# Fetching a tile's token rows ahead of the down weights, and splitting one shared product, in a mixture-of-experts kernel on one core

## The chip, the cores and the metric

The kernel runs on one core of one Trainium2 chip. A core has TensorE (PE, matrix products into PSUM), VectorE (DVE), ScalarE (ACT), GpSimd (POOL) and SyncE (SP, which only issues transfers here), each with its own instruction stream, and 16 DMA engines that all transfers share. The engines meet only at semaphores. The metric is the time of one execution on the device, in microseconds (us), as the median of several runs.

## The reference

Sixteen sequences of 64 tokens, 512 wide, go through four blocks, each added to its input: an attention over channels, a low-rank mixture, a cross attention, and a mixture of experts. The change lies in the last block. Cut to what matters:

```
x2 = layernorm(x).reshape(1024, 512)
gu_s = x2 @ shared_w_gate_up.T                      # 1024 x 1024
g_s, u_s = split(gu_s)
shared_out = silu(g_s) * u_s @ shared_w_down.T      # 1024 x 512
probs = softmax(x2 @ gate_w.T); topk_vals, topk_idx = top_k(probs, 2)
gu = einsum('th,eih->eti', x2, w_gate_up)           # 16 experts, 2 x 128 wide
g, u = split(gu)
out_e = einsum('eti,ehi->eth', silu(g) * u, w_down)
x = x + einsum('eth,te->th', out_e, combine) + shared_out
```

Only the two chosen experts of a token count, so the kernel computes those two.

## The kernel before, in words

The first 350 us are the three earlier blocks. Then the mixture of experts runs in this order: half of the shared part (`gate_up(0, q)` and `down(0, q)`), the slots, and the other half of the shared part (`gate_up(1, q)` and `down(1, q)`).

**Slots.** The 2048 pairs of a token and its expert are sorted by expert into tiles of 128 rows; there are 31 tiles (`SLOT_TILES`), each with one expert. GpSimd scatters the rows into the list `xs` in device memory (L542); the semaphore `dispatched` counts these transfers. Results go to the list `ys`, and GpSimd gathers them back by token at the end (L566).

**One slot step.** TensorE does in step n: the four transposes of the rows of tile n+1 (`turn_slots`, L1592); the gate and up products of tile n, twelve products of 256 columns because each fp32 operand is split into a high and a low part (L1258 to L1260); the transpose of the activated rows of tile n-1 (L1618, called the turn below); and the down product of tile n-2 (L1627). ScalarE does in the same step the high part of the turned rows of tile n+1 (SXh, L758), the tanh (TH in `Vs`, L780), the copy of the turned activations (AT, L785), the result of tile n-3 (L770), the high part of the gate and up weights of tile n+2 (`Wh`, L754) and the store of tile n-4 (L763). VectorE makes the low part of the rows (SXl) and the activation. GpSimd makes the low part `Wl` of the weights of tile n+2 (L551), after a tiny instruction (`tick`, L550) that takes the wait. `Wh` and `Wl` have two buffers, so the high part of tile n+2 can be written only when the products of tile n are done.

**SyncE in the slots.** For each tile s it reads the tile's expert number into a register (`value_load`, L385), fetches the tile's rows from `xs` (256 KB, L397) and the expert's down weights (256 KB, L400). Rows have four buffers, all in `CTX`; down weights have four, called `lora_in`, `lora_out`, `w1k` and `w1v` after what was in them earlier. The stream is in order. The rows of tile s wait until the rows of tile s-4 have been transposed (`r_xt`); the down weights of tile s wait for the down product of tile s-4 (`r_down`):

```
if s < SLOT_TILES:
    if s >= RAW:
        sp.wait_ge(r_xt, n(s - RAW + 1))
    ...
    sp.dma_start(slot_rows_in[:, r, :], slot_rows(io["xs"], n(s))).then_inc(ld_slots[r], 16)
if s >= RAW:
    sp.wait_ge(r_down, n(s - RAW + 1))
sp.dma_start(raw_dn(r), w[:, W_GU:W_COLS]).then_inc(ld_dn[r], 16)
```

So the rows of tile s+1 stand in the stream behind the wait for the down product of tile s-4. For s = 31 and 32 the same function fetches two chunks of shared weights (`late_gu`, 512 KB each, L391) in the place of rows.

**The end of the slots.** In step 31 TensorE first waits for the weights of shared chunk 0 and does `gate_up(1, 0)`: 12 products of 512 columns for the gate part and 12 for the up part. Then come the turn of tile 30, the down products of tiles 29 and 30, and `gate_up(1, 1)`. When the last results are stored, GpSimd gathers them (L566) and VectorE adds them to X (`add_routed`, L1131).

Of the kernel before, what the change touches and what calls it, by code (L numbers as in the profile page):

```python
# [33 lines left out]
PAIRS = BATCH * ROWS // P  # L34
# [5 lines left out]
EXPERTS, INTER, SHARED = 16, 128, 512  # L40
CHUNKS = SHARED // INTER
TOP_K = 2

SLOT_TILES = (TOP_K * BATCH * ROWS + EXPERTS * (P - 1)) // P
FILL = 4
FILLS = -(-SLOT_TILES // FILL)
W_GU = HC * 2 * INTER
# [4 lines left out]
def build(nc, io):  # L52
    with ExitStack() as ctx:
# [126 lines left out]
        RAW = 4  # L180
        slot_rows_in = CTX[:, RAW:2 * RAW, :]
        late_gu = [CTX[:, RAW + 2 * c:RAW + 2 * c + 2, :].rearrange("p a n -> p (a n)") for c in range(2)]
# [90 lines left out]
        def raw_dn(r):  # L273
            return raw_down[r]

        def slot_rows(list_, k):

            return list_[ds(k, 1)].rearrange("o p n -> (o p) n")

        def counter(base):  # L280

            return (lambda c: c) if base is None else (lambda c: RAW * base + c)
# [19 lines left out]
        WEIGHTS = SLOT_TILES + LATE  # L302
# [31 lines left out]
        @block.sync  # L334
        def _(sp):
            sp.dma_start(CTX[:, 0:1, :], ctx_rows[:, 0:1]).then_inc(ld_ctx[0], 16)
            for c in range(4):
                sp.dma_start(X[:, 2 * c:2 * c + 2, :], x_rows[:, 2 * c:2 * c + 2]).then_inc(ld_x[c], 16)
            sp.wait_ge(ld_wqk, 8 * 16)
            sp.wait_ge(ld_wv, 4 * 16)  # L340
            sp.dma_start(CTX[:, 1:, :], ctx_rows[:, 1:]).then_inc(ld_ctx[1], 16)
            sp.dma_start(lora_in[:, :, 0:P], io["lora_a"]).then_inc(ld_wb, 16)
            sp.dma_start(lora_in[:, :, P:P + LORAS], io["lora_r"]).then_inc(ld_wb, 16)
            sp.dma_start(lora_out[:, :], io["lora_b"]).then_inc(ld_wb, 16)
            sp.dma_start(br[:, :], io["br"].partition_broadcast(P)).then_inc(ld_wb, 16)
            sp.dma_start(w1q[:, :, :, :], io["w1q"]).then_inc(ld_wc, 16)
            sp.dma_start(w1k[:, :, :], io["w1k"]).then_inc(ld_wc, 16)
            sp.dma_start(w1v[:, :, :], io["w1v"]).then_inc(ld_wc, 16)
            sp.dma_start(w1o[:, :, :], io["w1o"]).then_inc(ld_wc, 16)
            sp.dma_start(gate_t[:, :, :], io["gate"]).then_inc(ld_wc, 16)  # L350
            for v in range(2):
                sp.dma_start(Wraw[:, v, :], io["w_all"][EXPERTS + v]).then_inc(ld_w[v], 16)

            sp.wait_ge(a_kps, PAIRS)
            sp.dma_start(CTXT[:, :, :], io["ctx_t"]).then_inc(ld_ctxt, 16)

            sp.wait_ge(zeroed, ZEROED)
            for r in range(FILLS):
                sp.dma_start(xs_fill[:, r], zeros[:, :].unsqueeze(1).broadcast_to([P, FILL, D])).then_inc(xs_filled, 16)

            def load_gu(first, last):
                for e in range(first, last):
                    sp.dma_start(GU[:, e, :], io["w_all"][e][:, 0:W_GU]).then_inc(ld_gu, 16)

            sp.wait_ge(c_wl, 1)
            load_gu(14, 16)
            sp.wait_ge(c_qps, PAIRS)
            load_gu(12, 14)
            sp.wait_ge(c_pt, UNITS * PAIRS)
            load_gu(0, 4)  # L370
            sp.wait_ge(c_pv, UNITS * PAIRS)
            load_gu(4, 8)
            sp.wait_ge(g_l, PAIRS)
            sp.wait_ge(g_cp, PAIRS)
            sp.wait_ge(g_lps, PAIRS)
            load_gu(8, 12)

            sp.wait_ge(g_chain, WEIGHED + ROUTE_STEPS)
            sp.wait_ge(d_wl, 2)

            def fetch(base, s):

                n, r = counter(base), s % RAW
                if s < SLOT_TILES:
                    e = sp.value_load(tile_expert[0:1, ds(n(s), 1)], min_val=0, max_val=EXPERTS - 1)  # L385
                    w = io["w_all"][ds(e, 1)].rearrange("o p n -> (o p) n")
                else:
                    w = io["w_all"][EXPERTS + 2 + s - SLOT_TILES]
                    sp.wait_ge(r_xt, s - 1)
                    c = s - SLOT_TILES  # L390
                    sp.dma_start(late_gu[c], w[:, 0:W_GU]).then_inc(ld_late[c], 16)  # L391
                if s < SLOT_TILES:
                    if s >= RAW:
                        sp.wait_ge(r_xt, n(s - RAW + 1))
                    if s == 0:
                        sp.wait_ge(dispatched, 16 * TOP_K * PAIRS)
                    sp.dma_start(slot_rows_in[:, r, :], slot_rows(io["xs"], n(s))).then_inc(ld_slots[r], 16)  # L397
                if s >= RAW:
                    sp.wait_ge(r_down, n(s - RAW + 1))
                sp.dma_start(raw_dn(r), w[:, W_GU:W_COLS]).then_inc(ld_dn[r], 16)  # L400

            for s in range(HEAD):
                fetch(None, s)
            with sp.Fori(0, LAPS) as i:
                for s in range(HEAD, HEAD + RAW):
                    fetch(i, s)
            for s in range(HEAD + RAW * LAPS, WEIGHTS):
                fetch(None, s)
            for t in range(PAIRS):
                sp.wait_ge(d_sum, t + 1)  # L410
                sp.dma_start(out_rows[:, t, :], X[:, t, :]).then_inc(d_out, 16)
            sp.wait_ge(d_out, 16 * PAIRS)
# [839 lines left out]
        def _(pe):  # L1252
# [282 lines left out]
                pe.matmul(bank(5)[:, 0:EXPERTS], all_ones[:, :], picked_sum[:, :], start=True, stop=True).then_inc(g_rank, 1)  # L1535


            def gate_up(k, q):
                v = (q + k) % 2
                if k:  # L1540
                    pe.wait_ge(r_wlg, SLOT_TILES + q % 2 + 1)
                else:
                    pe.wait_ge(d_wl, q % 2 + 1)
                if q >= 2:
                    pe.wait_ge(d_act, SHARED_UNITS * k + q - 1)
                tokens = slice(HALF_TILES * (q // 2), HALF_TILES * (q // 2 + 1))
                for part, done in enumerate((d_g, d_u)):
                    out = bank(2 * part + v).rearrange("p (a n) -> p a n", a=HALF_TILES)
                    for h in range(HC):
                        w = slice((2 * h + part) * INTER, (2 * h + part + 1) * INTER)  # L1550
                        last = three(out, Wh[:, v, w], Wl[:, v, w], XNTh[:, tokens, h, :], XNTl[:, tokens, h, :], h == 0,
                                     h == HC - 1)
                    last.then_inc(done, 1)

            def down(k, q):
                v = (q + k) % 2
# [39 lines left out]
            def slot_step(base, s):  # L1596
                n, v = counter(base), s % 2
                if s + 1 < SLOT_TILES:
                    turn_slots(base, s + 1)
                if s == SLOT_TILES:  # L1600
                    pe.wait_ge(r_at, SLOT_TILES - 1)
                    pe.wait_ge(r_act, SLOT_TILES - 1)
                    gate_up(1, 0)
                if s < SLOT_TILES:
                    pe.wait_ge(r_wlg, n(s + 1))
                    pe.wait_ge(r_xl, n(s + 1))
                    if s >= 2:
                        pe.wait_ge(r_act, n(s - 1))
                    for h in range(HC):
                        w = slice(h * 2 * INTER, (h + 1) * 2 * INTER)  # L1610
                        last = three(bank(v)[:, 0:2 * INTER], SXh[:, v, h, :], SXl[:, v, h, :], Wh[:, v, w], Wl[:, v, w],
                                     h == 0, h == HC - 1)
                    last.then_inc(r_gu, 1)
                if 1 <= s <= SLOT_TILES:
                    pe.wait_ge(r_act, n(s))
                    if s >= 3:
                        pe.wait_ge(r_at, n(s - 2))
                    pe.transpose(bank(3 - v)[:, 0:P], A2[:, 1 - v, :], ident[:, :]).then_inc(r_tr, 1)  # L1618
                if 2 <= s <= SLOT_TILES + 1:
                    r = (s - 2) % RAW  # L1620
                    pe.wait_ge(r_at, n(s - 1))
                    pe.wait_ge(ld_dn[r], laps(base, s - 2))
                    if s >= 4:
                        pe.wait_ge(r_y, n(s - 3))
                    else:
                        pe.wait_ge(d_y, HALF_TILES + s + 1)
                    pe.matmul(bank(6 + v), AT[:, v, :], raw_dn(r), start=True, stop=True).then_inc(r_down, 1)  # L1627

            turn_slots(None, 0)
            run_slots(pe, slot_step)  # L1630
            pe.wait_ge(r_at, SLOT_TILES)
            gate_up(1, 1)
            pe.wait_ge(r_y, SLOT_TILES)
            down(1, 0)
# [49 lines left out]
```

## Time and profile before

| what | value |
|---|---|
| median of 3 runs | 560.73 us (560.37 to 564.98) |
| the profiled execution's own time | 557.39 us |
| its span, first to last instruction | 555.7 us |
| TensorE busy, share of the span | 471.4 us, 85% |
| GpSimd, ScalarE, VectorE busy | 260.1, 251.6 and 341.7 us |
| mean granted TensorE clock | 0.966 of full speed |

The profile is of one execution. Its span leaves out 1.69 us that the execution's own time has around it. Busy shares are averages over blocks that have different limits; the slots take about a fifth of the span and have a limit of their own.

### The profile page before, as it was taken

The numbers are of one execution on the slowest core, as the hardware profiler recorded it, in microseconds if no ns is written. First come the engines' busy times: TensorE is split into PE (matmuls) and PEld (weight loads), VectorE is DVE, ScalarE is ACT, GpSimd is POOL, SyncE is SP. The second block draws the span as 40 slices with busy tenths as digits, with TensorE's granted clock in tenths as the row PEclk, the third lists the DMA queues.
The fourth block names the chain that finished last, engine by engine and source line by source line (L and its number), as shares of the span: only waits on it lengthen the run. The fifth ranks groups of instructions, "written<-read, shape, count | busy, mean of one in ns | idle before, by whom it ended". The sixth has DMA issues, their size and how long they took to land.

```text
span 555.7 us, 10609 instructions
## 1 busy us (share of the span) xinstructions
PE 471.4 (85%) x3463; PEld 360.9 (65%) x3463; DVE 341.7 (61%) x684; ACT 251.6 (45%) x539; POOL 260.1 (47%) x261
## 2 busy tenths in 40 slices
PE   0688999999978789999999958999777788888993
PEld 0456666666746578888888638878655556655772
DVE  4667767677586567787777957555432333335277
ACT  0465565665634344454344305203466676662310
POOL 3455554645571463123331206258567667664460
PEclk9799999999999999999999986799999999998997
DMA  6920000004950020000000170425566676774573
GB/s 191 367 97 2 1 0 0 1 1 155 405 199 0 1 77 2 1 0 0 0 0 16 61 302 2 151 112 192 173 189 218 201 214 213 215 219 158 171 224 135
DMA packets 29919, 64.80 MB, mean 117 GB/s; under 512 B 4672, under 2 KB 5184, under 8 KB 29504
## 3 DMA queue, kind: packets, MB, share of 16 engines
q1 hardware_dynamic: 21824, 47.77, 25.4%
q0 software_dynamic: 2560, 8.39, 4.6%
q10 hardware_dynamic: 5504, 8.23, 4.2%
q8 instruction: 18, 0.29, 0.2%
q14 instruction: 13, 0.11, 0.1%
HBM read 41.58 MB, written 22.81 MB: 116 GB/s over the span
## 4 chain that ended last, share of the span: by engine, by line
PE 47%; issue 15%; POOL 11%; DVE 9%; DMA 9%; ACT 4%; SPq 3%; POOLq 1%; DVEq 0%; ACTq 0%
PE banks L1258 7%; DMA CTX<-xs 7%; PE banks L1259 6%; PE banks L1260 6%; PE banks L1412 5%; POOL GU L475 4%; PE banks L1469 3%; POOL xs L542 3%; POOL GU L473 3%; PE banks L1627 3%; PE banks L1455 2%; PE banks L1592 2%; PE banks L1296 2%; PE banks L1308 1%; DMA X<-in_x 1%
## 5 line engine op out<-in xcount | busy, mean ns | idle before, releaser
L551 POOL TENSOR_TENSOR Wl<-GU,Wh 128x1024 fp32r<-128x1024 f32 x31 | 73.4, 2368 | 0.1
L601 ACT ACTIVATE GU<-banks,neg_max 128x512 f32<-128x512 f32 x64 | 43.4, 683 | 41.2 <-DVE neg_max L887 41.2
L473 POOL TENSOR_TENSOR GU<-GU,rsums 128x512 f32<-128x512 f32 x32 | 34.8, 1089 | 57.3 <-DVE rsums L892 57.3
L1196 DVE TENSOR_TENSOR SXl<-banks,SXh 128x512 fp32r<-128x512 f32 x31 | 21.4, 692 | 59.2 <-ACT SXh L758 59.2
L1258 PE MATMUL banks<-Wh,SXh 128*128 128x256 f32 (+1 forms) x156 | 51.1, 327 | 7.8 <-DVE SXl L1148 6.1
L512 POOL TENSOR_TENSOR XNTh<-KTh,block_mask 128x512 fp32r<-128x512 f32 x16 | 16.7, 1043 | 80.8 <-DVE KTl L980 80.8
L887 DVE TENSOR_REDUCE neg_max<-banks 128x1 f32<-128x512 f32 x64 | 41.0, 684 | 13.8 <-PE banks L1296 13.8
L1308 PE MATMUL banks<-ident,GU 128*128 128x128 f32 x256 | 39.3, 286 | 11.1 <-POOL GU L473 5.9
L1260 PE MATMUL banks<-Wh,SXl 128*128 128x256 f32 (+1 forms) x156 | 48.2, 309 | 0.0
L1259 PE MATMUL banks<-Wl,SXh 128*128 128x256 f32 (+1 forms) x156 | 48.1, 308 | 0.0
L689 ACT ACTIVATE GU<-banks 128x512 f32<-128x512 f32 x32 | 19.1, 596 | 55.2 <-PE banks L1455 55.2
L1308 PEld LDWEIGHTS banks<-ident,GU 128*128 128x128 f32 x256 | 28.0, 143 | 23.3 <-POOL GU L475 9.5
L1592 PEld LDWEIGHTS banks<-ident,CTX 128*128 128x128 f32 x124 | 13.3, 140 | 43.4 <-DMA CTX<-xs 38.2
L1592 PE MATMUL banks<-ident,CTX 128*128 128x128 f32 x124 | 20.0, 284 | 21.6 <-DMA CTX<-xs 21.4
L1258 PEld LDWEIGHTS banks<-Wh,SXh 128*128 128x128 f32 x156 | 29.9, 192 | 11.2 <-DVE SXl L1148 7.0
L1322 PE MATMUL banks<-GU,Vs 128*64 128x128 f32 x512 | 34.8, 279 | 0.0
L475 POOL TENSOR_TENSOR GU<-GU,rsums 128x512 f32<-128x512 f32 x32 | 33.4, 1044 | 0.0
L754 ACT ACTIVATE Wh<-GU 128x1024 fp32r x31 | 33.0, 1064 | 0.6 <-issue 0.6
L1033 DVE RECIPROCAL crec<-banks 128x128 f32<-128x128 f32 x32 | 30.4, 949 | 3.6 <-PE banks L1469 3.6
L1322 PEld LDWEIGHTS banks<-GU,Vs 128*64 128x64 f32 x512 | 27.3, 136 | 7.8 <-issue 7.0
L1260 PEld LDWEIGHTS banks<-Wh,SXl 128*128 128x128 f32 x156 | 29.9, 192 | 1.7
L1259 PEld LDWEIGHTS banks<-Wl,SXh 128*128 128x128 f32 x156 | 30.0, 192 | 1.5
(213 smaller groups left out, 1228.0 us busy)
## 6 DMA issues: line engine op xcount, KB each, us to landing
xs<-zeros SPq DMA_DIRECT2D x8, 1024.0 KB, 13.9
GU<-in_w_all SPq DMA_DIRECT2D x16, 512.0 KB, 5.2
CTX<-xs SPq DMA_DIRECT2D x31, 256.0 KB, 2.8
ys<-CTX ACTq DMA_DIRECT2D x31, 256.0 KB, 2.0
lora_in<-in_w_all SPq DMA_DIRECT2D x9, 256.0 KB, 2.7
X<-in_x SPq DMA_DIRECT2D x4, 512.0 KB, 5.9
CTX<-in_ctx_t SPq DMA_DIRECT2D x1, 2048.0 KB, 8.4
lora_out<-in_w_all SPq DMA_DIRECT2D x8, 256.0 KB, 2.7
```

The costliest lines, as they stand in the source:

```text
L473: gp.tensor_tensor(p_rows(n, 0), p_rows(n, 0), rsums[:, 2 * n:2 * n + 1].broadcast_to([P, D]), op=ALU.mult).then_inc(a_norm, 1)
L475: gp.tensor_tensor(p_rows(n, 1), p_rows(n, 1), rsums[:, 2 * n + 1:2 * n + 2].broadcast_to([P, D]), op=ALU.mult).then_inc(a_norm, 1)
L551: gp.tensor_tensor(Wl[:, v, 0:W_GU], w_gu, Wh[:, v, 0:W_GU].bitcast(F32), op=ALU.subtract).then_inc(r_wlg, 1)
L601: act.activation(p_rows(n, b), bank(s_bank), ACT.Exp, bias=neg_max[:, s_bank:s_bank + 1], accum_out=sums[:, 2 * n + b:2 * n + b + 1]).then ...
L754: act.activation(Wh[:, v, 0:W_GU], w_gu, ACT.Copy).then_inc(r_whg, 1)
L887: dve.tensor_reduce(neg_max[:, s_bank:s_bank + 1], bank(s_bank), AX.X, ALU.max, negate=True).then_inc(a_max, 1)
L1258: pe.matmul(out, lhs_h, rhs_h, start=first, stop=False)
L1259: pe.matmul(out, lhs_h, rhs_l, start=False, stop=False)
L1260: return pe.matmul(out, lhs_l, rhs_h, start=False, stop=final)
L1308: last = pe.transpose(bank(4 + b)[:, sc * P:(sc + 1) * P], p_rows(n, b)[:, sc * P:(sc + 1) * P], ident[:, :])
L1322: last = pe.matmul(bank(PV)[half[b], n * P:(n + 1) * P], Vs[:, p % 2, sc, half[b]], PT[:, n % 2, b, sc * P:(sc + 1) * P], start=(sc == 0), ...
L1592: last = pe.transpose(bank(4 + v)[:, h * P:(h + 1) * P], slot_rows_in[:, r, h * P:(h + 1) * P], ident[:, :])
```

## The change

SyncE's fetch is cut in two functions: rows of tile s, and down weights of tile s-2. One round of the stream now issues the rows of tile s and then the down weights of tile s-2, each with the wait that it had. The register read of the expert number goes with the down weights. On TensorE, `gate_up(1, 0)` is split: its gate part stays ahead of the last turn, its up part goes behind the two last down products. A wait for `r_at` ahead of the gate part is dropped; the up part stands behind the wait `r_at` for tile 30 that stood ahead of `gate_up(1, 1)`.

```diff
@@ -378,7 +378,16 @@
-            def fetch(base, s):
+            def fetch_rows(base, s):
+
+                n, r = counter(base), s % RAW
+                if s >= RAW:
+                    sp.wait_ge(r_xt, n(s - RAW + 1))
+                if s == 0:
+                    sp.wait_ge(dispatched, 16 * TOP_K * PAIRS)
+                sp.dma_start(slot_rows_in[:, r, :], slot_rows(io["xs"], n(s))).then_inc(ld_slots[r], 16)
+
+            def fetch_down(base, s):
 
                 n, r = counter(base), s % RAW
                 if s < SLOT_TILES:
@@ -386,25 +395,27 @@
                     w = io["w_all"][ds(e, 1)].rearrange("o p n -> (o p) n")
                 else:
                     w = io["w_all"][EXPERTS + 2 + s - SLOT_TILES]
-                    sp.wait_ge(r_xt, s - 1)
-                    c = s - SLOT_TILES
-                    sp.dma_start(late_gu[c], w[:, 0:W_GU]).then_inc(ld_late[c], 16)
-                if s < SLOT_TILES:
-                    if s >= RAW:
-                        sp.wait_ge(r_xt, n(s - RAW + 1))
-                    if s == 0:
-                        sp.wait_ge(dispatched, 16 * TOP_K * PAIRS)
-                    sp.dma_start(slot_rows_in[:, r, :], slot_rows(io["xs"], n(s))).then_inc(ld_slots[r], 16)
                 if s >= RAW:
                     sp.wait_ge(r_down, n(s - RAW + 1))
                 sp.dma_start(raw_dn(r), w[:, W_GU:W_COLS]).then_inc(ld_dn[r], 16)
+
+            def fetch(base, s):
+
+                if s < SLOT_TILES:
+                    fetch_rows(base, s)
+                elif s < WEIGHTS:
+                    c = s - SLOT_TILES
+                    sp.wait_ge(r_xt, s - 1)
+                    sp.dma_start(late_gu[c], io["w_all"][EXPERTS + 2 + c][:, 0:W_GU]).then_inc(ld_late[c], 16)
+                if s >= 2:
+                    fetch_down(base, s - 2)
...
-            def gate_up(k, q):
+            def gate_up(k, q, parts=(0, 1)):
...
-                for part, done in enumerate((d_g, d_u)):
+                for part in parts:
...
-                    last.then_inc(done, 1)
+                    last.then_inc((d_g, d_u)[part], 1)
...
                 if s == SLOT_TILES:
-                    pe.wait_ge(r_at, SLOT_TILES - 1)
                     pe.wait_ge(r_act, SLOT_TILES - 1)
-                    gate_up(1, 0)
+                    gate_up(1, 0, (0,))
...
             pe.wait_ge(r_at, SLOT_TILES)
+            gate_up(1, 0, (1,))
             gate_up(1, 1)
```

The first place is SyncE's stream at the start of the slots. `CTX<-xs` is a fetch of rows, TENSOR_LOAD with the ISA rows is the read of the expert number, `lora_in<-in_w_all` is a fetch of down weights. Before:

```order
L363 DMA GU<-in_w_all 128x1024 x3
L385 TENSOR_LOAD tile_expert [waits d_wl,g_chain]
L385 ISA x2
L397 DMA CTX<-xs 128x512 [waits dispatched]
L400 ISA
L400 DMA lora_in<-in_w_all 128x512
```

After:

```order
L363 DMA GU<-in_w_all 128x1024 x3
L388 DMA CTX<-xs 128x512 [waits dispatched,d_wl,g_chain]
L388 DMA CTX<-xs 128x512 x2
L394 TENSOR_LOAD tile_expert
L394 ISA x2
L400 ISA
L400 DMA lora_in<-in_w_all 128x512
```

Three fetches of rows now stand ahead of the first down weights, and from there on the rows are two tiles ahead in the stream.

The second place is SyncE's stream at the end of the slots; `CTX<-in_w_all` is a chunk of shared gate and up weights, and the down weights of tiles 28 to 32 go to `w1k`, `w1v` and `lora_in` or `lora_out`. Before:

```order
L397 DMA CTX<-xs 128x512 [waits r_xt]
L400 ISA [waits r_down]
L400 DMA w1k<-in_w_all 128x512
L391 DMA CTX<-in_w_all 128x1024 [waits r_xt]
L400 DMA w1v<-in_w_all 128x512 [waits r_down]
L391 DMA CTX<-in_w_all 128x1024 [waits r_xt]
L400 DMA lora_in<-in_w_all 128x512 [waits r_down]
```

After:

```order
L388 DMA CTX<-xs 128x512 [waits r_xt]
L394 TENSOR_LOAD tile_expert
L394 ISA x2
L400 ISA [waits r_down]
L400 DMA lora_in<-in_w_all 128x512
L409 DMA CTX<-in_w_all 128x1024 [waits r_xt]
L394 TENSOR_LOAD tile_expert
L394 ISA x2
L400 ISA [waits r_down]
L400 DMA lora_out<-in_w_all 128x512
L409 DMA CTX<-in_w_all 128x1024 [waits r_xt]
```

The first chunk of shared weights stood behind the down weights of tile 30 (`w1k`) and now stands behind those of tile 28 (`lora_in`).

The third place is TensorE at the end of the slots. `Vs` is the activation that the turn reads, `AT` the turned one that the down products read, `XNTh` and `XNTl` are the tokens of the shared products. Before, the last rows of 24:

```order
L1258 MATMUL banks<-XNTh,Wh 128x512
L1259 MATMUL banks<-XNTl,Wh 128x512
L1260 MATMUL banks<-XNTh,Wl 128x512
L1618 MATMUL banks<-ident,Vs 128x128 [waits r_at,r_act]
L1627 MATMUL banks<-lora_out,AT 128x512 [waits r_y,ld_dn1,r_at]
L1627 MATMUL banks<-w1k,AT 128x512 [waits r_y,ld_dn2,r_at]
L1258 MATMUL banks<-XNTh,Wh 128x512 [waits r_wlg,r_at]
```

After, the last rows of 12:

```order
L1269 MATMUL banks<-XNTh,Wh 128x512
L1270 MATMUL banks<-XNTl,Wh 128x512
L1271 MATMUL banks<-XNTh,Wl 128x512
L1628 MATMUL banks<-ident,Vs 128x128 [waits r_at,r_act]
L1637 MATMUL banks<-lora_out,AT 128x512 [waits r_y,ld_dn1,r_at]
L1637 MATMUL banks<-w1k,AT 128x512 [waits r_y,ld_dn2,r_at]
L1269 MATMUL banks<-XNTh,Wh 128x512 [waits r_wlg,r_at]
```

Twelve of the 24 products moved from ahead of the turn to behind the last down product; the product that follows it is now the first of the up part of chunk 0.

## Rows read from the trace of the kernel before

**Rows 1.** Chain of waits, end of the slots: start us, length us, what.

```profile
470.44 2.58 DMA CTX<-xs
473.07 0.66 PE banks L1592 x4
...
475.21 0.88 PE banks L1627 x2
476.25 0.33 SPq L400
...
477.64 2.59 DMA CTX<-xs
...
498.47 4.16 DMA CTX<-in_w_all
```

**Rows 2.** Waits in the slots, 393 to 503 us: total us, times, longest.

```profile
PEld banks L1592 <- DMA CTX<-xs: 36.9, 22, 2.8
...
PE banks L1592 <- DMA CTX<-xs: 20.5, 23, 2.0
```

**Rows 3.** Timeline of TensorE, step 3: start us, length, instruction [idle before <- releaser].

```profile
400.63 1.02 PE L1627 MATMUL banks<-lora_in,AT 128*128 128x512 f32 x2
401.49 0.60 PE L1592 MATMUL banks<-ident,CTX 128*128 128x128 f32 x4
401.85 0.36 PE L1258 MATMUL banks<-Wh,SXh 128*128 128x256 f32 x1
...
403.34 0.27 PE L1618 MATMUL banks<-ident,Vs 128*128 128x128 f32 x1
403.45 1.02 PE L1627 MATMUL banks<-lora_out,AT 128*128 128x512 f32 x2
```

**Rows 4.** Timeline of TensorE, steps 28, 30 and 31.

```profile
496.77 0.27 PE L1618 MATMUL banks<-ident,Vs 128*128 128x128 f32 x1
...
501.49 0.39 PE L1258 MATMUL banks<-Wh,SXh 128*128 128x256 f32 x1
...
506.42 0.47 PE L1258 MATMUL banks<-XNTh,Wh 128*128 128x512 f32 x1 [2.27 <-POOL Wl L551]
...
513.61 0.28 PE L1618 MATMUL banks<-ident,Vs 128*128 128x128 f32 x1
```

**Rows 5.** Timeline of ScalarE and GpSimd: the weights of tile 30, and of shared chunk 0.

```profile
497.30 0.60 ACT L770 ACTIVATE CTX<-banks 128x512 f32<-128x512 f32 x1
...
497.77 1.07 ACT L754 ACTIVATE Wh<-GU 128x1024 fp32r x1
...
499.06 2.37 POOL L551 TENSOR_TENSOR Wl<-GU,Wh 128x1024 fp32r<-128x1024 f32 x1
...
502.65 1.06 ACT L754 ACTIVATE Wh<-CTX 128x1024 fp32r<-128x1024 f32 x1 [1.29 <-DMA CTX<-in_w_all]
```

**Rows 6.** Stretches: us, busy PE PEld DVE ACT POOL (count), clock, DMA share, GB/s.

```profile
390.00:394.00 4.00, 1.60 (x13) 1.33 (x13) 1.46 (x3) 0.81 (x2) 1.63 (x1) 1.00 0.90 322
...
470.00:503.00 33.00, 27.62 (x177) 20.18 (x176) 11.44 (x27) 21.45 (x45) 22.45 (x17) 1.00 0.71 217
...
507.40:510.80 3.40, 3.40 (x9) 2.62 (x8) 3.24 (x2) 0.00 (x0) 2.26 (x1) 0.50 0.08 25
...
520.00:540.00 20.00, 20.00 (x89) 16.38 (x88) 10.40 (x17) 2.64 (x5) 15.41 (x16) 1.00 0.68 199
```

**Rows 7.** Timeline of SyncE and TensorE, start of the slots.

```profile
388.36 0.33 SPq L397 DMA_DIRECT2D CTX<-xs  x1
...
389.90 0.34 SPq L397 DMA_DIRECT2D CTX<-xs  x1
...
393.10 0.65 PE L1592 MATMUL banks<-ident,CTX 128*128 128x128 f32 x4 [1.48 <-DMA CTX<-xs]
```

**Rows 8.** Timeline of GpSimd and VectorE after the slots: first gather, first addition of gathered rows.

```profile
519.65 1.02 POOL L566 DMA_INDIRECT CTX<-ys,slot  x1 [9.99 <-DMA ys<-CTX]
...
536.18 0.74 DVE L1131 SCALAR_TENSOR_TENSOR X<-CTX,topw,X 128x512 f32<-128x512 f32 x1
```

More of the change, by code:

```diff
@@ L406, in _ @@
                     fetch(i, s)
-            for s in range(HEAD + RAW * LAPS, WEIGHTS):
+            for s in range(HEAD + RAW * LAPS, WEIGHTS + 2):
                 fetch(None, s)
```

## Prediction

> **What bounds the kernel now.** I read the chain of waits first, because it says what ended last at each step. In the slots it repeats every two steps: a fetch of rows lands, TensorE transposes them, does the products, and the down product ends; SyncE had waited for just that product, issues the down weights behind it, reads the next expert number, and only then issues the next rows [rows 1]. From one fetch to the same place two steps on it is 470.44 to 477.64, 7.20 us. The rows are late because of where they stand in the stream: their own buffer is long free. The list of waits confirms it: the transposes wait for rows 45 times, with 36.9 us on weight loads and 20.5 us on products, two views of the same pauses [rows 2]. From the first product of tile 3 at 401.85 to that of tile 30 at 501.49 [rows 3, 4] are 27 steps in 99.64 us, 3.69 us each. The chain's last fetch in the slots is the first chunk of shared weights: 4.16 us [rows 1], behind which ScalarE stood 1.29 us [rows 5] and TensorE 2.27 us [rows 4].
>
> So the question is what a step takes when the rows are there.
>
> **The rows leave the chain.** In the new order the rows of tile n+1 stand behind the wait for the down product of tile n-6, which ends step n-4; they are transposed at the start of step n. Between lie three steps. SyncE needs 1.55 us from the end of the down product (475.21 + 0.88) to the issue of rows (477.64), and they land 2.6 us later [rows 1], so even with steps of 3.1 us some 5 us are left. The row buffer itself holds back nothing: its wait is for a transpose in step n-4 too. What is queued behind SyncE's wait for the down product is now the rows three steps before their use; nobody waits for them. The down weights keep their wait (the down product four tiles earlier) and gain one transfer ahead of them whose wait ends earlier than theirs, so their four steps of lead stay; cost nothing, and if that lead were gone, the down product would wait 2.6 us as the transposes did.
>
> **What is late next.** Two limits compete.
>
> TensorE's own work: the down product holds it from 400.63 to 401.49, 0.86 us; the transposes from there to 401.85, 0.36; the products to 403.34, 1.49; the turn to 403.45, 0.11 [rows 3]. A step can't be under 2.82 us.
>
> The weights' two buffers: the high part of tile n+2 is written when the products of tile n are done, and the products of tile n+2 need the low part after it. In step 28 the turn, which stands right behind the products, starts at 496.77. ScalarE first copies a result (497.30), then starts the high part at 497.77; GpSimd starts the low part at 499.06 and takes 2.37 us, to 501.43; the products of tile 30 start at 501.49 [rows 4, 5]. That is 4.72 us from the turn to the products two tiles on, and it is a direct instance of the coming limit: here the products did wait for GpSimd. With 1.49 us of products it is 6.21 us for two steps, 3.105 us per step. It is the larger of the two, so I take it. TensorE then idles 0.28 us a step ahead of the products. GpSimd is busy 2.37 of 3.105, and ScalarE's copies for the next rows fit between its weights and its next tanh.
>
> Gain: 27 steps x (3.69 - 3.105) = **15.8 us**. Bounds: with 2.82 per step 23.5; if ScalarE comes to the weights later than in step 28, by a third of its 0.60 us result copy [rows 5] in each step, 3.3 per step and 10.5.
>
> **Shared weights.** The first chunk takes the part of tile 31 in the same two buffers. Before, its first product came 506.42 - 501.49 = 4.93 us after tile 30's [rows 4]; by the cycle above it comes 3.1 us after. Its fetch waits for the transposes of tile 29, early in step 28, and now stands behind the down weights of tile 28 only, whose wait is over by then. It is issued some 5.8 us ahead of tile 30's products (two steps less 0.4), lands 4.16 us later [rows 1], 1.6 us ahead of them, and ScalarE wants it 0.6 us ahead of them (turn of step 29 plus 497.77 - 496.77 [rows 4, 5]). About 1 us is left, so the wait goes: **1.8 us**; 0 if the transfer takes over 1.5 us longer.
>
> **Clock.** After TensorE's 2.27 us pause [rows 4] the first shared product ran 3.40 us at a granted clock of 0.50, the lower of the two levels, 1.2 GHz; 33 us with shorter pauses stayed at 1.00 [rows 6]. The new pause ahead of this product is 3.1 less 2.46 of work (products 1.49, turn 0.11, down product 0.86), about 0.65 us. I take the lower level as gone there: 3.40 x 0.50 = **1.7 us**, bounds 0 and 1.7.
>
> **Start.** The second fetch of rows is issued at 388.36 plus one issue, not behind down weights and a register read at 389.90, and the second transposes waited 1.48 us for it [rows 7]. Up to 1 us could go; the low part of tile 0's rows is due then too, and three fetches in a row share the engines. I take **0.3 us**, bounds 0 and 1.
>
> **The split.** It removes and adds no product. Twelve products, 2.8 us at full clock, move from ahead of the turn to behind the last down product, so results are stored and gathered that much earlier. Nobody waits for that: the first gather starts at 519.65, and the first addition of gathered rows, at 536.18, comes 16.5 us later and stands behind VectorE's shared work [rows 8]. The up part comes later than before by the turn and two down products; its activation is needed only after the 24 products of chunk 1. The dropped wait was over long before. I cost the split at 0; its cover is the time in which TensorE does the rest of the shared part (20.00 of 20.00 us busy at full clock [rows 6]). All that follows the first shared product shifts with it.
>
> Sum: 15.8 + 1.8 + 1.7 + 0.3 = 19.6 us. The profiled execution would go from 557.39 to 537.8 us. The median of the runs shown is 3.34 us above that execution, so I take the gain off the median: 560.73 - 19.6 = **541.1 us**.
>
> **Rivals.**
>
> *Transfers hold the step.* Each step moves three times 256 KB, 786 KB. At the 217 GB/s of the slots [rows 6] that is 3.62 us; if they can't go faster, the step gains 0.07 us, 1.9 in all, and with the shared weights' 1.8 the time is 557.0 us. Against it: the DMA share there is 0.71, and 322 GB/s were moved at 0.90 [rows 6], so a step's bytes need about 2.4 to 2.6 us. The Trainium skill, DMA: Bandwidth & Descriptors, in its section Issuing engines are not separate DMA queues, says that transfers from whichever issuing engine run on the same 16 engines and interleave. By that rule issuing rows earlier makes no room for them, and a full set of engines would leave the 557.0; the share of 0.71 says that they aren't full.
>
> *TensorE is the limit after all.* Should ScalarE start the weights earlier than in step 28, the step falls to 2.82: 7.7 us more gain, 533.4 us. Against it: 1.00 us of ScalarE's work stands between the turn and the weights.
>
> *The change doesn't free the rows.* If some wait in the stream that I take as over were not, as the register read for the down weights now ahead of the rows, the chain of [rows 1] would stay: 560.7 us.
>
> *The clock falls in the slots* (slower). TensorE's pauses come at other places, ahead of the products. A step at half clock costs 2 x 2.82 = 5.64 us of TensorE work, 2.5 more than 3.105; from eight such steps of the 27 the 19.6 us are gone, and with sixteen the time is 541.1 + 40 = 581 us. Against it: the new pauses, 0.28 us, are shorter than those of now, at which the clock stayed at 1.00 [rows 6].
>
> **How the numbers follow.** A measurement of this kernel tells about 1%, 5.6 us, from no change. Forecast 0.80, transfers 0.07, TensorE limit 0.05, rows not freed 0.04, clock 0.04. The low end takes in the TensorE limit: 533. The high end is the forecast with a step of 3.3 (5.3 us), no gain from the shared weights, the clock or the start (3.8): 550. The three cases beyond it have 0.15. Faster by over 1%: forecast and TensorE limit, 0.85, and 0.01 of the transfers' case, 0.86. Slower: the clock, 0.04. The rest, 0.10, is within 1%.
>
> **What would show it.** In the changed kernel's profile the transposes' waits for rows fall from 45 to a few; the products wait for GpSimd's low part, some 0.3 us a step; steps are 3.1 us; ScalarE doesn't wait for the shared weights; the stretch at 0.50 behind the slots is gone; the first gather starts about 5 to 7 us earlier ahead of the end than before, and the end of the kernel doesn't use that. The forecast is wrong if the transposes still wait for rows, if the DMA share goes to 0.9 or more with longer landings, or if the products wait for something that isn't in the list.

## Result, and the profile after

| | before | after |
|---|---|---|
| median of 4 runs each | 560.55 us (558.79 to 564.98) | 541.66 us (538.88 to 542.20) |
| profiled execution's own time | 557.39 us | 541.24 us |
| its span | 555.7 us | 539.5 us |
| TensorE busy, share of the span | 471.4 us, 85% | 473.6 us, 88% |
| mean granted TensorE clock | 0.966 | 0.961 |

The ratio of after to before is 0.9642, 95% interval 0.9577 to 0.9707. The forecast was 541.1 us, with a range of 533 to 550.

The waits between 392 and 490 us in the changed kernel come first: engine and line, what it waited for, total us, times, longest. Line numbers of TensorE have moved by 10 or 11: L1603 are the transposes, L1269 the products.

```profile
POOL tick L561 <- ACT Wh L765: 22.9, 29, 5.9
...
PEld banks L1269 <- POOL Wl L562: 6.8, 16, 1.3
...
PE banks L1269 <- POOL Wl L562: 4.1, 15, 1.1
...
PEld banks L1603 <- DMA CTX<-xs: 1.8, 2, 1.6
...
PE banks L1603 <- DMA CTX<-xs: 1.2, 1, 1.2
```

Compare [rows 2]: 45 waits for rows have become three, all at the start of the slots. What stands highest on TensorE now is the low part of the weights, which GpSimd makes. GpSimd itself waits for ScalarE's high part: that is the cycle of the two weight buffers.

TensorE's timeline gives the steps and the end of the slots; it answers to [rows 3] and [rows 4].

```profile
404.45 0.36 PE L1269 MATMUL banks<-Wh,SXh 128*128 128x256 f32 x1
...
405.95 0.27 PE L1628 MATMUL banks<-ident,Vs 128*128 128x128 f32 x1
...
410.68 0.39 PE L1269 MATMUL banks<-Wh,SXh 128*128 128x256 f32 x1 [0.16 <-POOL Wl L562]
...
488.59 0.38 PE L1269 MATMUL banks<-Wh,SXh 128*128 128x256 f32 x1 [0.33 <-POOL Wl L562]
...
490.06 0.27 PE L1628 MATMUL banks<-ident,Vs 128*128 128x128 f32 x1
...
491.92 0.47 PE L1269 MATMUL banks<-XNTh,Wh 128*128 128x512 f32 x1 [0.72 <-POOL Wl L562]
...
494.76 0.27 PE L1628 MATMUL banks<-ident,Vs 128*128 128x128 f32 x1
```

From tile 3's products (404.45) to tile 30's (488.59) are 84.14 us for 27 steps, 3.116 us each, against 3.69. The line at 410.68 is the first product of tile 5, 4.73 us after the turn at 405.95 that stands right behind the products of tile 3. The first shared product follows 3.33 us behind tile 30's products, against 4.93, and the pause ahead of it is 0.72 us, not 2.27.

SyncE's timeline shows the new order at the start, and the first chunk of shared weights near the end (before: [rows 7] and the chain of [rows 1]).

```profile
390.06 1.28 SPq L388 DMA_DIRECT2D CTX<-xs  x3
392.37 0.35 SPq L400 DMA_DIRECT2D lora_in<-in_w_all  x1
...
482.51 0.34 SPq L409 DMA_DIRECT2D CTX<-in_w_all  x1
```

ScalarE no longer waits for that chunk, and GpSimd's first gather is at 500.78 (before: [rows 5] and [rows 8]). The rows are from the timeline of ScalarE, GpSimd and VectorE; the last is the first addition of gathered rows.

```profile
487.65 0.60 ACT L781 ACTIVATE CTX<-banks 128x512 f32<-128x512 f32 x1
488.13 1.07 ACT L765 ACTIVATE Wh<-CTX 128x1024 fp32r<-128x1024 f32 x1
...
489.42 2.35 POOL L562 TENSOR_TENSOR Wl<-CTX,Wh 128x1024 fp32r<-128x1024 f32 x1
...
500.78 1.02 POOL L577 DMA_INDIRECT CTX<-ys,slot  x1 [5.82 <-DMA ys<-CTX]
...
520.01 0.74 DVE L1142 SCALAR_TENSOR_TENSOR X<-CTX,topw,X 128x512 f32<-128x512 f32 x1
```

Four stretches of the changed kernel, in the columns of [rows 6]: the start of the slots, the middle, the first shared products, and the rest of the shared part.

```profile
395.00:398.00 3.00, 3.00 (x15) 3.00 (x16) 0.48 (x1) 0.20 (x2) 0.00 (x0) 0.52 0.89 270
430.00:470.00 40.00, 38.65 (x246) 29.38 (x244) 16.53 (x39) 30.60 (x65) 32.60 (x25) 1.00 0.75 249
490.00:494.00 4.00, 3.28 (x14) 2.13 (x14) 1.19 (x3) 2.00 (x4) 3.33 (x3) 1.00 0.79 235
503.00:523.00 20.00, 20.00 (x88) 16.38 (x88) 9.28 (x15) 2.63 (x5) 13.65 (x15) 1.00 0.71 208
```

The clock in the first shared products is 1.00, the higher level (2.4 GHz), where [rows 6] has 0.50. But at the start of the slots the mean over 395 to 398 us is 0.52, a stretch at the lower level (1.2 GHz) that the profile of before doesn't have.

The two spans differ by 16.20 us, and five pieces make it up:

| piece | before | after | gain |
|---|---|---|---|
| up to the first fetch of rows (code not changed) | 388.36 | 390.06 | -1.70 |
| first fetch to tile 3's products | 13.49 | 14.39 | -0.90 |
| 27 steps | 99.64 | 84.14 | 15.50 |
| tile 30's products to the first shared product | 4.93 | 3.33 | 1.60 |
| first shared product to the end of the span | 49.28 | 47.58 | 1.70 |

The first piece is the scatter's varying start, 365.97 to 370.21 us in the ten profiles of this study, whatever the kernel. The second is the open question that the result left: a loss where the prediction had a small gain.

### The profile page after: what moved, and what is told of

Its sections match the earlier page's. It is cut to its first block, busy times and chain, and to the rows that moved or that the text cites. A ratio compares the mean times of both kernels' runs of the same rounds, so it can differ in the third digit from the quotient of the medians.

```text
span 539.5 us, 10609 instructions
## 1 busy us (share of the span) xinstructions
PE 473.6 (88%) x3463; PEld 366.1 (68%) x3463; DVE 339.4 (63%) x684; ACT 249.7 (46%) x539; POOL 259.9 (48%) x261
## 4 chain that ended last, share of the span: by engine, by line
PE 42%; issue 26%; POOL 13%; DVE 9%; ACT 4%; POOLq 2%; DMA 1%; DVEq 0%; SPq 0%; ACTq 0%
PE banks L1269 6%; PE banks L1423 5%; PE banks L1270 5%; PE banks L1271 5%; POOL GU L486 4%; PE banks L1480 3%; POOL GU L484 3%; POOL Wl L562 3%; POOL xs L553 3%; PE banks L1466 2%; PE banks L1531 2%; POOLq L270 2%; PE banks L1307 2%; PE banks L1319 2%; DMA X<-in_x 1%
## 5 line engine op out<-in xcount | busy, mean ns | idle before, releaser
L1269 PE MATMUL banks<-Wh,SXh 128*128 128x256 f32 (+1 forms) x156 | 52.2, 335 | 11.1 <-DVE SXl L1159 6.1
L1269 PEld LDWEIGHTS banks<-Wh,SXh 128*128 128x128 f32 x156 | 30.4, 195 | 19.7 <-DVE SXl L1159 7.0
L1423 PEld LDWEIGHTS banks<-GU 128*128 128x128 f32 x256 | 29.7, 192 | 1.4 <-issue 0.8
L1423 PE MATMUL banks<-GU 128*128 128x128 f32 x256 | 29.9, 276 | 0.0
```

Source lines behind the costliest of these rows:

```text
L1269: pe.matmul(out, lhs_h, rhs_h, start=first, stop=False)
L1423: last = pe.matmul(by_head[:, :, hd, :], w1q[:, h, hd, :], XNT[:, p % 2, h, :], start=(h == 0), stop=(h == HC - 1))
```

## The experiments

The theory: rows stood behind a wait in SyncE's stream that wasn't theirs; once they are ahead of it, the step is set by the two weight buffers, and the shared weights and the clock give the rest. The split is worth nothing. The rivals were that the split carries part of the gain, that the transfers hold the new step, and that the shared weights' and the clock's terms are something else.

### The two parts apart

The fetch order alone: the changed kernel with the shared product whole, ahead of the turn.

```diff
                 if s == SLOT_TILES:
+                    pe.wait_ge(r_at, SLOT_TILES - 1)
                     pe.wait_ge(r_act, SLOT_TILES - 1)
-                    gate_up(1, 0, (0,))
+                    gate_up(1, 0)
...
             pe.wait_ge(r_at, SLOT_TILES)
-            gate_up(1, 0, (1,))
             gate_up(1, 1)
```

> The new order of the fetches alone, the shared product whole again ahead of the last turn. My theory (all of the gain is the rows, the shared weights' earlier fetch and the clock behind them; the split is worth nothing, since nobody waits for the gathers): 541.7 us, within 1.5 us of the full change, with steps of 3.12 us and the first gather some 2.8 us closer to the end. Rival (the split brings part of the gain, since results are stored and gathered 2.8 us earlier): 544.5 us.

Measured: 542.06 us (539.80 to 542.93), ratio 0.9627 (0.9585 to 0.9669). That is the whole gain, within the intervals. The first gather on GpSimd:

```profile
504.48 1.02 POOL L577 DMA_INDIRECT CTX<-ys,slot  x1 [8.52 <-DMA ys<-CTX]
```

It comes at 504.48, 36.0 us ahead of the end of its span of 540.5, the distance that the kernel before has (555.7 - 519.65); in the changed kernel it is 38.7. So the split does bring the gathers forward, by 2.7 us, and nothing in the time answers to it.

The split alone: the kernel before, with the split of the changed kernel.

```diff
-            def gate_up(k, q):
+            def gate_up(k, q, parts=(0, 1)):
...
-                    pe.wait_ge(r_at, SLOT_TILES - 1)
                     pe.wait_ge(r_act, SLOT_TILES - 1)
-                    gate_up(1, 0)
+                    gate_up(1, 0, (0,))
...
             pe.wait_ge(r_at, SLOT_TILES)
+            gate_up(1, 0, (1,))
             gate_up(1, 1)
```

> The split alone on the old order of the fetches. My theory: 560.6 us, no change, with the chain of the kernel before (two steps in 7.2 us) and the first gather 2.8 us or more earlier. Rival (the split is worth the 2.8 us of twelve products that the last results no longer wait for): 557.8 us.

Measured: 563.04 us (561.04 to 564.82) beside 562.96 for the kernel before on that chip, ratio 1.0004 (0.9974 to 1.0033). No change; the rival's 2.8 us would be a ratio of 0.995, outside the interval. Its 27 steps take 101.18 us, 3.75 each, as slow as before, and its first gather comes 38.7 us ahead of the end of its span of 561.3:

```profile
522.60 1.02 POOL L566 DMA_INDIRECT CTX<-ys,slot  x1 [5.94 <-DMA ys<-CTX]
```

So in the old order the split alone brings the gathers forward by the same 2.7 us, for no time. In the new order the runs with and without it agree within their intervals.

### The new limit

ScalarE makes the high part of the weights ahead of the result of tile n-3, not behind it, so that the buffers turn faster; the transfers of a step stay as they are.

```diff
-                if 3 <= s < SLOT_TILES + 3:
-                    result(base, s - 3)
                 if s + 2 < WEIGHTS:
                     gu_high(base, s + 2, w_gu)
+                if 3 <= s < SLOT_TILES + 3:
+                    result(base, s - 3)
```

> The full change, and ScalarE makes the high part of the next weights ahead of the result copy instead of behind it. My theory (the two buffers of the weights hold the step; the cycle is 4.72 us from the turn to the products two tiles on plus 1.49 of products, and 0.47 of it is the copy): 2.87 us per step, 27 x 0.25 = 6.6 us less, 535.0 us. Rival one (the transfers hold the step at 786 KB per 3.12 us): 541.7 us, no change. Rival two (TensorE's work of 2.82 us already holds it in part, so that less comes): 538 us.

Measured: 535.51 us (534.91 to 536.61), ratio 0.9522 (0.9486 to 0.9558). Only the order of two ScalarE instructions has changed, and the time goes where the weights' cycle says. From tile 3's products (405.25) to tile 30's (483.32) are 78.07 us, 2.89 per step. One stretch over most of its slots:

```profile
410.00:484.00 74.00, 73.73 (x482) 58.36 (x482) 32.02 (x78) 61.55 (x129) 64.48 (x53) 1.00 0.85 268
```

The engines moved 268 GB/s at a share of 0.85, where the changed kernel had 249 at 0.75. The transfers therefore did not hold its step. The Trainium skill, DMA: Bandwidth & Descriptors, in its section Issuing engines are not separate DMA queues, has all transfers interleave on the same 16 engines. That they interleave no row here shows; the rows show that the share of those engines, with SyncE's fetches and ScalarE's stores in each step, went from 0.75 to 0.85 and that no step paid for it.

The next version puts the weights right behind the tanh.

```diff
                     act.activation(TH[:, v, :], bank(v)[:, 0:INTER], ACT.Tanh, scale=0.5).then_inc(r_th, 1)
+                if s + 2 < WEIGHTS:
+                    gu_high(base, s + 2, w_gu)
                 if 1 <= s <= SLOT_TILES:
...
-                if s + 2 < WEIGHTS:
-                    gu_high(base, s + 2, w_gu)
```

> The changed kernel with the high part of the weights made by ScalarE right behind the tanh, ahead of the copy of the turned activations and of the result. Theory: in the run with the weights ahead of the result the step came to about 2.88 us, near TensorE's own 2.82; the weights' cycle is here (5.74 - 0.16)/2 = 2.79 us, so TensorE alone holds the step: 2.83 us, 27 x 0.05 = 1.4 us under that run's 535.5, 534 us. Rival 1: the copy of the turned activations now stands behind 1.07 us of weights, and the down product, which ends the step, waits for it: the step goes to 2.82 + 0.5 or more, 549 us or over. Rival 2: the transfers hold the step at what that run has, 0.85 share and 268 GB/s: no change from 535.5 us.

Measured: 533.44 us (532.93 to 534.32), ratio 0.9483 (0.9457 to 0.9509): the fastest version here. Its stretch over most of its slots, and from TensorE's timeline two turns one step apart:

```profile
410.00:480.00 70.00, 70.00 (x476) 57.08 (x473) 30.89 (x75) 58.98 (x126) 62.64 (x51) 1.00 0.83 275
```

```profile
439.92 0.27 PE L1628 MATMUL banks<-ident,Vs 128*128 128x128 f32 x1
...
442.75 0.27 PE L1628 MATMUL banks<-ident,Vs 128*128 128x128 f32 x1
```

TensorE is busy 70.00 of 70.00 us and a step is 2.83 us here (2.82 on the mean of 27). The copy of the turned activations does come later, and nobody waits for it. The sum of TensorE's own work in the prediction, 2.82 us, is this floor. The prediction gave 533.4 us for it, from 560.73 before, which is a ratio of 0.951; this version has 0.948.

### How far ahead the rows must be

The changed kernel with the rows one tile ahead of the down weights instead of two.

```diff
-                if s >= 2:
-                    fetch_down(base, s - 2)
+                if s >= 1:
+                    fetch_down(base, s - 1)
...
-            for s in range(HEAD + RAW * LAPS, WEIGHTS + 2):
+            for s in range(HEAD + RAW * LAPS, WEIGHTS + 1):
```

> The changed kernel with the rows fetched one tile ahead of the down weights, not two. Theory (place in the stream): the rows of tile n+1 stand behind the wait for the down product of tile n-5, which ends step n-3; two steps of 3.1 us lie between, 6.2 us, and issue and landing take 1.55 + 2.6 = 4.15 us, so the rows are there some 2 us early: step 3.1 us, the time of the changed kernel, 541.7 us. Rival: the second tile of lead is needed, because rows and down weights land later when they share the engines with the weights ahead of them; the transposes wait again, some 0.3 us a step, 27 x 0.3 = 8 us: 550 us.

Measured: 542.95 us (541.17 to 543.70), ratio 0.9641 (0.9608 to 0.9673), beside 0.9642 for two tiles. Its waits of TensorE between 392 and 490 us:

```profile
PEld banks L1269 <- POOL Wl L562: 5.4, 10, 1.4
...
PE banks L1269 <- POOL Wl L562: 4.7, 14, 1.1
...
PEld banks L1603 <- DMA CTX<-xs: 1.8, 2, 1.6
...
PE banks L1603 <- DMA CTX<-xs: 1.2, 1, 1.2
```

They are close to those of the changed kernel: three waits for rows, and the rest for GpSimd's low part. What counts is which wait stands ahead of the rows in the stream; the second tile of lead is slack.

### The shared weights and the clock

The two late chunks go back to their old place, behind the down weights of tile 30, in the changed kernel.

```diff
-                elif s < WEIGHTS:
-                    c = s - SLOT_TILES
-                    sp.wait_ge(r_xt, s - 1)
+                elif s >= WEIGHTS:
+                    c = s - WEIGHTS
+                    sp.wait_ge(r_xt, SLOT_TILES - 1 + c)
```

> The full change, but the two chunks of shared weights are fetched at their old place, behind the down weights of tile 30. My theory (the wait for the chunk and the drop of the clock behind it are terms of their own, 1.6 and 1.7 us): 545.0 us, with TensorE idle some 2.3 us ahead of the first shared product and 3.4 us at the granted clock 0.50 behind that. Rival (the drop of the clock belongs to the slower slots before, not to this pause): 543.3 us, no stretch at 0.50.

Measured: 544.65 us (542.59 to 545.53), ratio 0.9673 (0.9632 to 0.9714). The time lies near the theory's, but the profile doesn't bear out the theory's reason. First TensorE, then the stretch behind the pause:

```profile
491.01 0.38 PE L1269 MATMUL banks<-Wh,SXh 128*128 128x256 f32 x1 [0.23 <-POOL Wl L562]
...
495.65 0.47 PE L1269 MATMUL banks<-XNTh,Wh 128*128 128x512 f32 x1 [2.04 <-POOL Wl L562]
```

```profile
495.60:499.00 3.40, 3.35 (x14) 2.61 (x15) 1.68 (x3) 1.25 (x3) 0.93 (x2) 1.00 0.34 127
```

The pause is back, 2.04 us, and the first shared product comes 4.64 us after tile 30's, not 3.33. But the clock behind it stays at 1.00, as the rival has it. Of the 2.8 us by which this span (543.3) exceeds that of the fetch order alone (540.5), the pause has 1.3 and the start of the scatter (370.21 against 368.62) 1.6: nothing is left for a clock. So this profile shows the transfer's term, and it speaks against the clock's: here the pause came without the fall. The medians, 544.65 and 542.06, have intervals that overlap. Two more runs went after that.

One fetches the chunks later still, behind the activation of tile 29.

```diff
-                    sp.wait_ge(r_xt, SLOT_TILES - 1 + c)
+                    sp.wait_ge(r_act, SLOT_TILES - 1)
```

(The line with the minus is that of the run above.)

> The changed kernel with the two chunks of shared weights fetched later than in the run that put them back to their old place: behind the activation of tile 29. In that run's profile this activation ended 2.8 us after the chunk was issued, so TensorE's pause ahead of the first shared product goes from 2.04 to about 4.8 us. Theory (a long pause costs clock as well): the products behind it run some 3.4 us at half clock, 1.7 us on top: 544.65 + 2.8 + 1.7 = 549.2 us, and the profile shows a granted clock near 0.50 there. Rival: the pause costs its own length alone, clock 1.00 behind it: 547.5 us.

Measured: 549.44 us (548.53 to 551.29), ratio 0.9768 (0.9734 to 0.9802). TensorE, and the stretch behind its pause:

```profile
497.44 0.77 PE L1269 MATMUL banks<-XNTh,Wh 128*128 128x512 f32 x1 [4.70 <-POOL Wl L562]
...
502.70 0.42 PE L1628 MATMUL banks<-ident,Vs 128*128 128x128 f32 x1
```

```profile
497.40:502.60 5.20, 5.16 (x12) 4.07 (x13) 4.09 (x4) 0.00 (x0) 2.55 (x2) 0.50 0.01 3
```

Twelve products take 5.26 us (497.44 to 502.70) at 0.50, the lower level (1.2 GHz); in the run above the same twelve take 2.85 (495.65 to 498.50). The clock costs 2.41 us and the longer pause 2.66, 5.07 together, and the medians differ by 4.8, with the kernel before at 562.96 and 563.17 beside them. The rival, the pause alone, had 2.8. So the clock can fall behind the faster slots too, at a pause of this length.

The other is the kernel before once more, unchanged.

> The kernel before once more, for the clock in its profile. Theory: the pause of about 2.3 us ahead of the first shared product is there again, and so is the half clock behind it, some 3.4 us; the clock in the first 15 us of the slots is 1.00 or falls for some 3 us, as it varies from one execution to the next. Rival: the half clock behind the pause was a chance of the one execution: 1.00 there.

Measured: 562.71 us in one run, span 561.0. First TensorE, then two stretches: the start of the slots, and the first shared products.

```profile
511.82 0.77 PE L1258 MATMUL banks<-XNTh,Wh 128*128 128x512 f32 x1 [2.26 <-POOL Wl L551]
```

```profile
395.00:398.00 3.00, 2.02 (x10) 2.02 (x11) 0.55 (x2) 0.60 (x1) 0.00 (x0) 0.62 1.01 343
511.80:515.20 3.40, 3.38 (x8) 2.72 (x9) 2.83 (x3) 1.06 (x1) 2.11 (x2) 0.50 0.47 171
```

Behind the pause, 2.26 us, the clock is at 0.50 for 3.4 us, as in [rows 6]. In the first profile it fell 1.0 us after the first shared product (507.4 against 506.42), here with it. The split alone, with the old order, shows it too: a pause of 2.16 us, then 0.54 from 512.2 to 515.6. And at the start this second profile of the kernel before has the fall that the first lacks.

### The start

The stretch from 395 to 398 us bears on the open piece. In eight of the ten profiles the clock falls for some 3 us at the start of the slots; in two, the first profile of the kernel before and the run with the weights ahead of the result, it stays at 1.00. (That run differs from the changed kernel only from step 3 on, where the first result is copied.) Measured from the first fetch of rows to the turn of tile 2:

| start of the slots, us | old order of fetches | new order |
|---|---|---|
| clock at 1.00 | 14.98 | 14.76 |
| clock fell | 17.17, 16.73 | 15.89, 15.74, 15.61, 15.98, 15.93, 15.56 |

Like against like the new order gains 0.2 us with a steady clock (one profile each) and about 1.2 us with a fall (16.95 - 15.79, the means). The loss of 0.90 us between the first profiles of the two kernels sets a profile with a steady clock against one with a fall; it is no difference between the two orders. The fall comes with either order, in two of three profiles with the old and in six of seven with the new.

Taking the second profile of the kernel before, in which the clock fell as in the changed one, the spans differ by 561.0 - 539.5 = 21.5 us: 0.48 ahead of the first fetch, 1.28 from there to the turn of tile 2, 16.61 over 27 steps, 1.53 to the first shared product and 1.60 behind it. The medians' 18.9 us lie between the two pairs.

## Why the prediction held, and where it didn't

**The step** carried the forecast: 3.105 us predicted, 3.116 measured, 15.5 us of gain against 15.8. The mechanism is confirmed from both sides: shortening the weights' cycle alone lowers the step (2.89, then 2.82 us), and the transfers have room at 0.85. The cycle itself can be read off: from the turn to the products two tiles on, 4.72 us in the prediction, the changed kernel takes 4.70 to 4.79 us for each of the tiles 5 to 30, and the run with the weights ahead of the result 4.23 to 4.32 (4.72 less the copy's 0.47 is 4.25). One detail was off: not each step loses 0.28 us. Turns follow each other at 2.97 and 3.27 us in alternation, and the profile has the products wait for the low part in about every second step (15 waits on PE). From a turn to the next products are some 1.48 and 1.78 us, where TensorE's own work is 1.33, so 0.15 and 0.45 us are lost; only the mean is as worked out. The upper bound of 3.3 us per step was too wide by its own reason: 0.2 us more in a cycle of two steps is 0.1 us per step, 3.2.

**Shared weights**: 1.6 us against 1.8; the first product comes 3.33 us behind tile 30's, not 3.1; it has the longer of the two alternating steps, where the prediction took their mean. Putting the chunks back takes 1.3 of it away.

**Clock**: 1.70 and 1.60 us in two pairs of profiles, against 1.7. The size held; the reason that the prediction gave, the pause ahead of the first shared product, is shown only in part. Behind pauses of 2.16, 2.26, 2.27 and 4.70 us the products ran at the lower level, behind 0.28 to 0.80 (five profiles) and 2.04 us at the higher. Why the pause of 2.04 us left the clock alone and that of 2.16 us didn't stays open. The length may not be all of it: the kernels with 2.16 to 2.27 us had also waited 0.2 to 1.2 us for rows in the steps before, the one with 2.04 us only some 0.3 us in every second step. So whether the shared weights' earlier fetch or the faster slots gave the 1.7 us back is not shown.

**Start**: the sum had +0.3 with bounds of 0 and 1, and the two first profiles gave -0.9. In like executions the new order gained 0.2 us with a steady clock, near the term, and 1.2 with a fall. What the sum left out is the fall itself: it was worked out from one profile of before, in which the clock stays at 1.00 there, and the repetition of that profile has it fall.

**The gathers** are the step that missed. The prediction had the first gather 5 to 7 us earlier ahead of the end; it is 2.7 (38.72 against 36.05). The gather follows the turn of tile 30 by 6.0 us in both kernels (513.61 to 519.65, 494.76 to 500.78), and against the first shared product that turn moved from 7.19 us behind it to 2.84. Of these 4.35 us the clock's 1.7 shift the end as well; only the twelve products that moved count, 2.65 us. The split alone shows the same 2.7. As predicted, the end doesn't use it: the first addition of gathered rows comes 19.2 us behind the first gather, 16.5 before.

**Rivals**: the transfers and the rows that stay bound did not come: 0.75 of the transfer engines, and three waits for rows. The clock that falls in the slots came once and not in eight steps or more: in six of the seven profiles with the new order it fell behind a pause of 0.73 to 0.90 us ahead of tile 0's products, and it was 1.00 from 430 to 470 us. The old order has such a fall too, in two of three. TensorE as the limit was the right floor, and took a further change of ScalarE's order to reach.

## What to carry to other kernels

In an in-order stream of transfers, ask of each one which wait stands ahead of it and whether that wait is its own; here a transfer stood behind a product of the same loop, and one tile earlier was enough. When such a chain is broken, work out the next one from buffers and durations at one step of the trace: the turn-to-products distance of one step gave the new step to within 1%, and pointed to the ScalarE instructions whose order was worth another 8 us. Before a piece of a few microseconds is put down to a change, look whether the clock was the same there in both profiles, and profile the unchanged kernel twice.

## What the runs showed of the hardware

The clock fell to 0.50, the lower level, for some 3 us at the start of the slots in eight of ten profiles, with the same kernel once so and once not; what decides it was not tried. With the old order the profiles with the fall had waited 1.78 and 2.03 us for the second rows, the steady one 1.48; with the new order the pause ahead of tile 0's products was 0.73 to 0.90 us with the fall and 0.73 without. Against the one steady profile of each order the start took about 2.0 us more with the old (16.95 - 14.98) and 1.0 with the new (15.79 - 14.76). In the old order that isn't the clock's alone: 0.36 and 0.70 us of it were lost before, as the second transposes start 5.10 and 5.44 us behind the first fetch there and 4.74 in the steady profile.

Two casts of the same shape on VectorE took 1.86 and 0.42 us in the changed kernel, the first beside GpSimd's subtraction and the second behind it:

```profile
492.58 2.39 POOL L562 TENSOR_TENSOR Wl<-CTX,Wh 128x1024 fp32r<-128x1024 f32 x1
...
493.40 1.86 DVE L1215 CAST Wh<-w1v 128x512 fp32r<-128x512 f32 x1 [2.21 <-DMA w1v<-in_w_all]
...
495.90 0.42 DVE L1215 CAST Wh<-lora_in 128x512 fp32r<-128x512 f32 x1
```

The long one started while GpSimd's instruction ran and ended 0.29 us behind it (495.26 and 494.97). The Trainium skill, SBUF — State Buffer, in its section SBUF: two separate sides, calls the port pair that VectorE and GpSimd share an exclusive lock, which GpSimd or a VectorE operation in a two-port mode holds for its whole instruction. These two casts agree with that, if they run in such a mode, which no row shows. In the kernel before both casts start beside such a subtraction; they take 2.12 and 2.63 us and end 0.29 and 0.28 us behind it. No wait for the two casts stands in the profile of the changed kernel.
